# Running the second FFN product one token group behind the first, with a doubled hidden buffer

## The chip, the cores and the metric

The kernel runs on the 8 cores of one Trainium2 chip. Each core takes one of the 8 sequences of 4096 tokens, with a full copy of the weights, and no core talks to another. The time is device microseconds (us) of the slowest core. It is measured without the profiler in several executions; beside that there is one profiled execution, whose slowest core (core 6) is the one that all rows below come from, unless a row names another.

## The reference

One transformer layer in pre-norm form, x of shape (8, 4096, 1024), 8 experts of width 512, 2 of them with a gate other than zero per token:

```python
x = x + attention(layernorm(x), Wq, Wk, Wv)          # causal, one head of 1024
y = layernorm(x)
logits = cos(y, centroids) + y @ w_route.T
gates = softmax over the 2 largest of 8 logits, the others 0
h = gelu(einsum('bsd,edh->bseh', y, w1) + b1)        # all 8 experts for all tokens
expert_out = einsum('bseh,ehd->bsed', h, w2) + b2
x = x + einsum('bse,bsed->bsd', gates, expert_out)
```

## The kernel before

Each core works in three stages, one behind the other: projections (q, k, v), attention with routing, and the FFN, called stage C here. Only stage C is touched. It starts in the trace near 1190 us, and its full-size weights are loaded into one SBUF tensor `arena`: W1 in the first half (four parts, `c_gp_w1e`, L695), W2 in the second half (four parts, `c_gp_w2l`, L709), then b2 (L755). All are issued by GpSimd's queue, in this order, as soon as the attention stage no longer needs the place.

Stage C runs over 16 groups `gc` of 256 tokens. Every engine has its own queue, and the order of work in it is the order in which the Python code emits it; the engines meet at semaphores only. For one group the code before emits:

- `c_sync_g` (SyncE's queue, SP below): two loads, `ln2Tg` (normalised tokens, transposed, 512 KB, L807) and `x2g` (the residual, 1 MB, L810). Both go to buffer `gc % 2` of two. From group 2 on SP waits before them for the last first-product matmul of group gc-2 (L805) and for `out_ev` of the second tile of group gc-2 (L806), that is, for the addition that read `x2g` last.
- `c_pe_gbc` (TensorE, four pairs, L828) and `c_ve_gbc` (VectorE, L837): spread the gates of 8 experts over 128 partitions. They need `gT2`, the transposed gates.
- `c_pe_h` (TensorE, L857): 32 hidden blocks `hc` of 8 matmuls of 256 columns, 256 matmuls in all. The first waits for both loads of its group (`x2g_ld[gc]` is the count after the second one) and for the spread gates. The psum tile is one of two, so block hc waits for the GELU of block hc-2.
- `c_ac_gelu` (ScalarE, L875): GELU of each block into `hT[:, hc, :]`. `c_ve_gm` (VectorE, L884): multiplies the block by the gate of its expert, in place. The last of these is `gm_last`.
- `c_pe_w2`, once for each 128-token tile `tl` of the group (TensorE, L903 and L905, bias matmuls L908 and L911): 64 matmuls of 512 columns that read all 32 blocks of `hT`, and 2 for the bias. The first tile waits for `gm_last` of the same group and, in group 0, for W2 and b2.
- `c_ve_out` (VectorE, L922): psum plus `x2g` into `outsb`, which gives `out_ev`; `c_gp_out` (GpSimd's queue, L929): store of 512 KB.
- `emit_c_gates(gc + 1)`: two transposes on TensorE (L783) and the copy to `gT2` on VectorE (L795).

So TensorE's order before is gbc(0), h(0), w2(0), gates(1), gbc(1), h(1), w2(1), gates(2) and so on. `hT` has one buffer.

Of the kernel before, what the change touches and what calls it, by code (L numbers as in the profile page):

```python
# [19 lines left out]
BF16 = mybir.dt.bfloat16  # L20
AF = mybir.ActivationFunctionType
ALU = mybir.AluOpType
# [12 lines left out]
VOFF = 32768  # L35
# [4 lines left out]
def build(debug_taps=False):  # L40
    nc = bass.Bass("TRN2", target_bir_lowering=False)
# [21 lines left out]
    out_h = nc.dram_tensor("out", [NTOK, D], F32, kind="ExternalOutput").ap()  # L63

    V = {}

    with ExitStack() as topctx:
        E = topctx.enter_context

        arena = E(nc.sbuf_tensor("arena", [128, 65544], BF16))  # L70
# [29 lines left out]
        sPe = Ctr("sPe")  # L100
        sAc = Ctr("sAc")
        sVe = Ctr("sVe")
# [4 lines left out]
        sG = [Ctr("sG0"), Ctr("sG1")]  # L107
        sW1p = [Ctr("sW1p%d" % i) for i in range(4)]
        sW2c = Ctr("sW2c")
        sB2 = Ctr("sB2")  # L110
        sSel = Ctr("sSel")
        sF = [Ctr("sF0"), Ctr("sF1")]
# [3 lines left out]
        blk = E(nc.Block())  # L116
# [280 lines left out]
        with ExitStack() as pa2:  # L397
# [118 lines left out]
            for g2 in range(8):  # L516
# [53 lines left out]
                for tl in range(4):  # L570
                    t = 4 * g2 + tl
# [161 lines left out]
        with ExitStack() as pc:  # L733
            Ec = pc.enter_context
            gT2 = Ec(nc.sbuf_tensor("gT2", [NEXP, 2, 256], BF16))
            gbc = Ec(nc.sbuf_tensor("gbc", [128, 8, 256], BF16))
            ln2Tg = Ec(nc.sbuf_tensor("ln2Tg", [128, 2, KD, 256], BF16))
            x2g = Ec(nc.sbuf_tensor("x2g", [128, 2, 2048], F32))
            outsb = Ec(nc.sbuf_tensor("outsb", [128, 2, D], F32))
            hT = Ec(nc.sbuf_tensor("hT", [128, 32, 256], BF16))  # L740
            b2s = Ec(nc.sbuf_tensor("b2_s", [NEXP, D], BF16))
            ph = [Ec(nc.psum_tensor("ph0", [128, 512], F32)),
                  Ec(nc.psum_tensor("ph1", [128, 512], F32))]
# [25 lines left out]
            x2g_ld = [None] * 16  # L769
# [4 lines left out]
            def emit_c_gates(g):  # L774
                def c_pe_gT(pe, g=g):
                    pe.wait_ge(sVe.h, gates_done[2 * g + 1])
                    if g == 0:
                        pe.wait_ge(sVe.h, a2_ve_end)
                        pe.wait_ge(sAc.h, a2_ac_end)
                    if g >= 1:  # L780
                        pe.wait_ge(sVe.h, V["gT2cp_%d" % (g - 1)])
                    for tl in range(2):
                        mm = pe.transpose(ptG[0:8, tl * 128:tl * 128 + 128],  # L783
                                          gates_tm[:, (2 * g + tl) * 8:
                                                   (2 * g + tl + 1) * 8],
                                          ident[:])
                    V["gTtr_%d" % g] = sPe.inc(mm)
                blk.tensor(c_pe_gT)

                def c_ve_gT(v, g=g):  # L790
                    v.wait_ge(sPe.h, V["gTtr_%d" % g])
                    if g >= 2:
                        v.wait_ge(sPe.h, w2_done[2 * (g - 2) + 1])
                    V["gT2cp_%d" % g] = sVe.inc(
                        v.tensor_copy(gT2[:, g % 2, :], ptG[0:8, 0:256]))  # L795
                blk.vector(c_ve_gT)

            emit_c_gates(0)

            for gc in range(16):  # L800
# [42 lines left out]
                for hc in range(32):  # L843
                    def c_pe_h(pe, gc=gc, hc=hc):
                        if hc == 0:
                            pe.wait_ge(sG[gc % 2].h, x2g_ld[gc])
                            pe.wait_ge(sVe.h, V["gbc_cp_%d_1" % gc])
                        if hc == 1:
                            pe.wait_ge(sVe.h, V["gbc_cp_%d_2" % gc])
                        if gc == 0:  # L850
                            pe.wait_ge(sW1p[hc // 8].h, V["w1_%d" % (hc // 8)])
                        if hc >= 2:
                            pe.wait_ge(sAc.h, V["gelu_%d_%d" % (gc, hc - 2)])
                        elif gc >= 1:
                            pe.wait_ge(sAc.h, V["gelu_%d_%d" % (gc - 1, 30 + hc)])
                        for kd in range(KD):
                            mm = pe.matmul(  # L857
                                ph[hc % 2][:, 0:256],
                                arena[:, kd * 4096 + hc * 128:
                                      kd * 4096 + hc * 128 + 128],  # L860
                                ln2Tg[:, gc % 2, kd, :],
                                start=(kd == 0), stop=(kd == KD - 1))
                        V["h_%d_%d" % (gc, hc)] = sPe.inc(mm)
                        if hc == 31:
                            V["h_last_%d" % gc] = sPe.n
                    blk.tensor(c_pe_h)

                    def c_ac_gelu(s, gc=gc, hc=hc):
                        if gc == 0 and hc == 0:
                            s.wait_ge(sSl[0].h, sSl[0].n)  # L870
                            s.wait_ge(sSl[1].h, sSl[1].n)
                            s.wait_ge(sVe.h, a2_ve_end)
                        s.wait_ge(sPe.h, V["h_%d_%d" % (gc, hc)])
                        V["gelu_%d_%d" % (gc, hc)] = sAc.inc(
                            s.activation(hT[:, hc, :], ph[hc % 2][:, 0:256],  # L875
                                         AF.Gelu, bias=b1s[:, hc:hc + 1]))
                    blk.scalar(c_ac_gelu)

                    def c_ve_gm(v, gc=gc, hc=hc):
                        v.wait_ge(sAc.h, V["gelu_%d_%d" % (gc, hc)])  # L880
                        if hc == 0:
                            v.wait_ge(sVe.h, V["gbc_cp_%d_3" % gc])
                        e = hc // 4
                        V["gm_%d_%d" % (gc, hc)] = sVe.inc(v.tensor_tensor(  # L884
                            hT[:, hc, :], hT[:, hc, :], gbc[:, e, :], ALU.mult))
                        if hc == 31:
                            V["gm_last_%d" % gc] = sVe.n
                    blk.vector(c_ve_gm)

                for tl in range(2):  # L890
                    t = 2 * gc + tl

                    def c_pe_w2(pe, gc=gc, tl=tl, t=t):
                        pe.wait_ge(sVe.h, V["gm_last_%d" % gc])
                        if gc == 0 and tl == 0:
                            pe.wait_ge(sW2c.h, sW2c.n)
                            pe.wait_ge(sB2.h, V["w2b2"])
                        if t >= 2:
                            pe.wait_ge(sVe.h, out_ev[t - 2])
                        for hc in range(32):  # L900
                            lhs = hT[:, hc, tl * 128:tl * 128 + 128]
                            b = VOFF + hc * 1024
                            pe.matmul(pout[tl][:, 0:512], lhs, arena[:, b:b + 512],  # L903
                                      start=(hc == 0), stop=False)
                            pe.matmul(pout[tl][:, 512:1024], lhs,  # L905
                                      arena[:, b + 512:b + 1024],
                                      start=(hc == 0), stop=False)
                        pe.matmul(pout[tl][:, 0:512],  # L908
                                  gT2[0:8, gc % 2, tl * 128:tl * 128 + 128],
                                  b2s[0:8, 0:512], start=False, stop=True)  # L910
                        mm = pe.matmul(pout[tl][:, 512:1024],  # L911
                                       gT2[0:8, gc % 2, tl * 128:tl * 128 + 128],
                                       b2s[0:8, 512:1024], start=False, stop=True)
                        w2_done[t] = sPe.inc(mm)
                    blk.tensor(c_pe_w2)

                    def c_ve_out(v, gc=gc, tl=tl, t=t):
                        v.wait_ge(sPe.h, w2_done[t])
                        v.wait_ge(sG[gc % 2].h, x2g_ld[gc])
                        if t >= 2:  # L920
                            v.wait_ge(sF[t % 2].h, out_st[t - 2])
                        out_ev[t] = sVe.inc(v.tensor_tensor(  # L922
                            outsb[:, tl, :], pout[tl][:],
                            x2g[:, gc % 2, tl * 1024:(tl + 1) * 1024], ALU.add))
                    blk.vector(c_ve_out)

                    def c_gp_out(gp, t=t, tl=tl):
                        gp.wait_ge(sVe.h, out_ev[t])
                        out_st[t] = sF[t % 2].inc(gp.dma_start(  # L929
                            out=out_h[t * 128:(t + 1) * 128, :],  # L930
                            in_=outsb[:, tl, :]), 16)
                    blk.gpsimd(c_gp_out)

                if gc + 1 < 16:
                    emit_c_gates(gc + 1)

            def fin_sync(sync):
                sync.wait_ge(sF[0].h, sF[0].n)
# [47 lines left out]
```

## Time and profile before

| what | us |
|---|---|
| median of the executions without profiler (2 runs, 2344.96 to 2345.22) | 2345.09 |
| the profiled execution, its own time | 2323.08 |
| its span on the slowest core, core 6 | 2321.5 |
| spans of the other cores | 2307.6 to 2316.9 |
| stage C, from the last w1/w2 weight issue to the end | about 1130 |

The span is the time from the first to the last instruction of the slowest core; all sums below are made on it. TensorE is busy for 1919.1 us of it (83%). The profile's page also shows the granted TensorE clock as a share of full speed: 1.0 is 2.4 GHz and 0.5 is 1.2 GHz.

### The profile page before, as it was taken

To read this page: it belongs to the slowest core of one execution; us is meant where nothing else is said; L and a number is where in the kernel's file an instruction comes from. 1 tells how busy PE (TensorE), PEld (TensorE's weight loads), DVE (VectorE), ACT (ScalarE), POOL (GpSimd) and SP (SyncE) were. 2 spreads that over 40 slices of the span, in tenths; PEclk is the share of its full clock that TensorE was granted. 3 is DMA by queue.
4 is the path that set the end of the run, shared out by engine and by line. 5 is a ranking of instruction groups with operands and counts; after the bars stand their busy time and mean duration, and the time that the engine had idled before them with its cause. 6 is when DMAs were issued, how large, how long until landed. Compare 5 with 4: busy or idle time off the path is not lost.

```text
span 2321.5 us, 32864 instructions; the slowest of 8 cores (2307.6 to 2321.5 us)
## 1 busy us (share of the span) xinstructions
PE 1919.1 (83%) x12322; PEld 1146.4 (49%) x12448; DVE 645.5 (28%) x1654; ACT 538.8 (23%) x1204; POOL 126.8 (5%) x161
## 2 busy tenths in 40 slices
PE   2888888865777888999926499999999999999998
PEld 2666666632333334444414156555555655555554
DVE  2222222126445243241331022222222122222221
ACT  2433333321111221212002022221122222222121
POOL 0000000001111010010020000000000000000000
PEclk9999999987879999999968699999999999999999
DMA  8311111122222121121169511111110011111100
GB/s 150 80 56 55 55 55 55 37 96 91 73 100 87 46 87 65 46 73 37 46 134 161 100 37 46 46 46 46 46 46 23 34 46 37 46 46 46 46 19 19
DMA packets 41165, 142.82 MB, mean 62 GB/s; under 512 B 4114, under 2 KB 4114, under 8 KB 37938
## 3 DMA queue, kind: packets, MB, share of 16 engines
q0 software_dynamic: 25552, 73.42, 13.0%
q1 hardware_dynamic: 15458, 67.28, 9.4%
q8 instruction: 103, 1.69, 0.3%
q14 instruction: 52, 0.43, 0.1%
HBM read 113.44 MB, written 50.33 MB: 71 GB/s over the span
## 4 chain that ended last, share of the span: by engine, by line
PE 69%; DVE 12%; DMA 7%; issue 6%; ACT 3%; another core or an unknown queue 2%; DVEq 1%; POOL 0%; ACTq 0%; SPq 0%; POOLq 0%
PE ph L857 21%; PE pout L905 10%; PE psc L543 10%; PE pqk L359 10%; PE pout L903 9%; DMA x_scr<-x2b 3%; PE pctx L593 3%; PE pctx L595 3%; DMA arena<-w1s 2%; DVE x2b L616 2%; DMA wqkv<-wkT 2%; DVE stt L249 1%; DVE stt L619 1%; DVE scr L250 1%
## 5 line engine op out<-in xcount | busy, mean ns | idle before, releaser
L857 PE MATMUL ph<-ln2Tg,arena 128*128 128x256 bf16 x4096 | 495.1, 287 | 39.6 <-DMA arena<-w1s 37.5
L857 PEld LDWEIGHTS ph<-ln2Tg,arena 128*128 128x128 bf16 x4096 | 391.0, 102 | 146.6 <-issue 47.3
L905 PE MATMUL pout<-arena,hT 128*128 128x512 bf16 x1024 | 389.6, 380 | 66.5 <-DMA b_s<-b 41.1
L875 ACT ACTIVATE hT<-ph,b_s 128x256 bf16<-128x256 f32 x512 | 242.4, 473 | 848.7 <-PE ph L857 848.7
L903 PE MATMUL pout<-arena,hT 128*128 128x512 bf16 x976 | 371.5, 381 | 0.0
L359 PE MATMUL pqk<-xlnT,wqkv 128*128 128x256 bf16 x2048 | 258.2, 293 | 75.9 <-ACT qstage L377 59.0
L543 PE MATMUL psc<-qbuf,arena 128*128 128x512 bf16 x1127 | 267.8, 398 | 38.3 <-ACT probsT L556 29.9
L359 PEld LDWEIGHTS pqk<-xlnT,wqkv 128*128 128x128 bf16 x2048 | 213.5, 105 | 121.3 <-issue 80.4
L884 DVE TENSOR_TENSOR hT<-hT,gbc 128x256 bf16<-128x256 bf16 x512 | 149.6, 292 | 385.4 <-ACT hT L875 385.4
L593 PE MATMUL pctx<-arena,probsT 128*128 128x512 bf16 x504 | 199.5, 396 | 37.3 <-DVE x2b L616 37.3
L595 PE MATMUL pctx<-arena,probsT 128*128 128x512 bf16 x515 | 205.3, 399 | 21.0 <-DVE x2b L616 19.6
L543 PEld LDWEIGHTS psc<-qbuf,arena 128*128 128x128 bf16 x1152 | 116.0, 102 | 186.9 <-issue 65.1
L903 PEld LDWEIGHTS pout<-arena,hT 128*128 128x128 bf16 x1024 | 100.4, 98 | 190.1 <-issue 73.9
L922 DVE TENSOR_TENSOR outsb<-pout,x2g 128x1024 f32<-128x1024 f32 x32 | 39.2, 1224 | 493.8 <-PE pout L911 308.6
L905 PEld LDWEIGHTS pout<-arena,hT 128*128 128x128 bf16 x1024 | 100.4, 98 | 118.1 <-issue 1.6
L556 ACT ACTIVATE probsT<-psc 128x512 bf16<-128x512 f32 x144 | 84.3, 596 | 162.1 <-PE psc L543 159.8
L593 PEld LDWEIGHTS pctx<-arena,probsT 128*128 128x128 bf16 x528 | 53.1, 101 | 123.7 <-issue 69.1
L320 PE MATMUL pv<-wqkv,xlnT 128*128 128x512 bf16 x496 | 109.7, 379 | 2.8 <-DMA wqkv<-wvT 2.0
L306 DVE COPY xlnT<-ptr 128x1024 bf16<-128x1024 bf16 x32 | 20.7, 687 | 285.1 <-PE ptr L296 285.1
L598 PE MATMUL pctx<-arena,probsT 128*128 128x1 bf16 x528 | 89.2, 169 | 1.1 <-issue 0.4
L598 PEld LDWEIGHTS pctx<-arena,probsT 128*128 128x128 bf16 x528 | 53.2, 101 | 71.2 <-issue 14.4
L639 ACT ACTIVATE stt<-stt 128x1 f32<-128x1 f32 x32 | 6.5, 203 | 337.1 <-DVE stt L631 337.1
(91 smaller groups left out, 1070.7 us busy)
## 6 DMA issues: line engine op xcount, KB each, us to landing
xbuf<-x SPq DMA_DIRECT2D x32, 512.0 KB, 3.5
xr<-x SPq DMA_DIRECT2D x32, 512.0 KB, 3.6
x_scr<-x2b POOLq DMA_DIRECT2D x32, 512.0 KB, 3.7
x2g<-x_scr SPq DMA_DIRECT2D x16, 1024.0 KB, 7.6
out<-outsb POOLq DMA_DIRECT2D x32, 512.0 KB, 3.0
qt_scr<-qstage POOLq DMA_DIRECT2D x16, 512.0 KB, 3.8
qbuf<-qt_scr SPq DMA_DIRECT2D x8, 1024.0 KB, 6.7
ln2t_scr<-ln2Ts POOLq DMA_DIRECT2D x32, 256.0 KB, 3.2
```

The lines of the kernel that those rows point to most:

```text
L320: mm = pe.matmul(pv[tl][:, half * 512:(half + 1) * 512], xlnT[:, g % 2, kd, tl * 128:(tl + 1) * 128], wqkv[:, 2, kd, half * 512:(half + 1) ...
L359: mm = pe.matmul(pqk[u % 2][:, 0:256], wqkv[:, proj, kd, m * 128:(m + 1) * 128], xlnT[:, g % 2, kd, :], start=(kd == 0), stop=(kd == KD - 1))
L543: mm = pe.matmul(psc[jj % 3][:], arena[:, kd * 4096 + j * 128:kd * 4096 + j * 128 + 128], qbuf[:, g2 % 2, kd, :], start=(kd == 0), stop=(k ...
L556: s.activation(probsT[:, j, :], psc[jj % 3][:], AF.Exp, scale=1.0 / 32.0))
L593: pe.matmul(pctx[:, 0:512], lhs, arena[:, base:base + 512], start=st, stop=sp)
L595: pe.matmul(pctx[:, 512:1024], lhs, arena[:, base + 512:base + 1024], start=st, stop=sp)
L598: mm = pe.matmul(pctx[:, 1024:1025], lhs, arena[:, ONESCOL:ONESCOL + 1], start=st, stop=sp)
L857: mm = pe.matmul(ph[hc % 2][:, 0:256], arena[:, kd * 4096 + hc * 128: kd * 4096 + hc * 128 + 128], ln2Tg[:, gc % 2, kd, :], start=(kd == 0 ...
L875: s.activation(hT[:, hc, :], ph[hc % 2][:, 0:256], AF.Gelu, bias=b1s[:, hc:hc + 1]))
L884: V["gm_%d_%d" % (gc, hc)] = sVe.inc(v.tensor_tensor(hT[:, hc, :], hT[:, hc, :], gbc[:, e, :], ALU.mult))
L903: pe.matmul(pout[tl][:, 0:512], lhs, arena[:, b:b + 512], start=(hc == 0), stop=False)
L905: pe.matmul(pout[tl][:, 512:1024], lhs, arena[:, b + 512:b + 1024], start=(hc == 0), stop=False)
```

## The change

- `hT` gets a second buffer: group gc uses `hT[:, gc % 2]`. From group 2 on the first GELU of a group waits for the last second-product matmul of group gc-2.
- The second product, the addition and the store of a group are gathered in `emit_c_tail(gc)`, word for word as before but for the `gc % 2`. The loop now calls `emit_c_tail(gc - 1)` behind the first product of group gc, and `emit_c_tail(15)` once behind the loop.
- `emit_c_gates(gc + 1)` stays the last thing in the loop body.
- `c_sync_g`, `c_pe_gbc` and `c_pe_h` are not edited. Their waits are the same expressions.

TensorE's order is now gbc(0), h(0), gates(1), gbc(1), h(1), w2(0), gates(2), gbc(2), h(2), w2(1), gates(3) and so on to h(15), w2(14), w2(15).

```diff
-            hT = Ec(nc.sbuf_tensor("hT", [128, 32, 256], BF16))
+            hT = Ec(nc.sbuf_tensor("hT", [128, 2, 32, 256], BF16))
...
+            def emit_c_tail(gc):
+                for tl in range(2):
+                    t = 2 * gc + tl
+
+                    def c_pe_w2(pe, gc=gc, tl=tl, t=t):
+                        pe.wait_ge(sVe.h, V["gm_last_%d" % gc])
+                        if gc == 0 and tl == 0:
+                            pe.wait_ge(sW2c.h, sW2c.n)
+                            pe.wait_ge(sB2.h, V["w2b2"])
+                        if t >= 2:
+                            pe.wait_ge(sVe.h, out_ev[t - 2])
+                        for hc in range(32):
+                            lhs = hT[:, gc % 2, hc, tl * 128:tl * 128 + 128]
...
+                        out_ev[t] = sVe.inc(v.tensor_tensor(
+                            outsb[:, tl, :], pout[tl][:],
+                            x2g[:, gc % 2, tl * 1024:(tl + 1) * 1024], ALU.add))
...
             emit_c_gates(0)
...
+                        if hc == 0 and gc >= 2:
+                            s.wait_ge(sPe.h, w2_done[2 * (gc - 2) + 1])
                         s.wait_ge(sPe.h, V["h_%d_%d" % (gc, hc)])
                         V["gelu_%d_%d" % (gc, hc)] = sAc.inc(
-                            s.activation(hT[:, hc, :], ph[hc % 2][:, 0:256],
+                            s.activation(hT[:, gc % 2, hc, :], ph[hc % 2][:, 0:256],
...
-                            hT[:, hc, :], hT[:, hc, :], gbc[:, e, :], ALU.mult))
+                            hT[:, gc % 2, hc, :], hT[:, gc % 2, hc, :],
+                            gbc[:, e, :], ALU.mult))
...
-                for tl in range(2):
-                    t = 2 * gc + tl
-
-                    def c_pe_w2(pe, gc=gc, tl=tl, t=t):
...
+                if gc >= 1:
+                    emit_c_tail(gc - 1)
 
                 if gc + 1 < 16:
                     emit_c_gates(gc + 1)
+
+            emit_c_tail(15)
```

## Rows read from the trace of the kernel before

**Rows 1.** The page: shares of the chain that ended last, by line.
```profile
PE ph L857 21%; PE pout L905 10%; PE psc L543 10%; PE pqk L359 10%; PE pout L903 9%; DMA x_scr<-x2b 3%; PE pctx L593 3%; PE pctx L595 3%; DMA arena<-w1s 2%; DVE x2b L616 2%; DMA wqkv<-wkT 2%; DVE stt L249 1%; DVE stt L619 1%; DVE scr L250 1%
```

**Rows 2.** Chain of waits, group 0 into group 1: start us, length us, what.
```profile
1245.43 8.82 PE ph L857 x64
...
1259.65 9.10 PE ph L857 x64
1268.74 40.54 another core or an unknown queue
...
1309.80 0.63 PE pout L905
...
1340.84 0.23 PE pout L911
...
1344.81 29.82 PE ph L857 x256
```

**Rows 3.** Chain of waits, first products of groups 2 and 3.
```profile
1408.98 30.52 PE ph L857 x256
1439.58 0.48 ACT hT L875
1440.16 0.30 DVE hT L884
...
1440.92 0.38 PE pout L905
...
1473.49 30.68 PE ph L857 x256
```

**Rows 4.** Core 1, line 903: idle TensorE time, total us and times, by releaser.
```profile
  DVE hT L884: 20.5, 15
```

**Rows 5.** Timeline, joints of groups 1/2 and 2/3: start us, us, what, [idle before <-releaser].
```profile
1404.70 0.37 PE L911 MATMUL pout<-b_s,gT 8*128 8x512 bf16 x1
1405.31 1.22 DVE L922 TENSOR_TENSOR outsb<-pout,x2g 128x1024 f32<-128x1024 f32 x1 [13.23 <-PE ptG L783]
...
1406.99 0.43 SPq L810 DMA_DIRECT2D x2g<-x_scr  x1
...
1415.97 0.47 ACT L875 ACTIVATE hT<-ph,b_s 128x256 bf16<-128x256 f32 x1 [0.40 <-PE ph L857]
...
1416.84 0.47 ACT L875 ACTIVATE hT<-ph,b_s 128x256 bf16<-128x256 f32 x1 [0.40 <-PE ph L857]
...
1471.59 0.43 SPq L810 DMA_DIRECT2D x2g<-x_scr  x1
```

**Rows 6.** SP's own waits from 1340 us on: total us, times, longest.
```profile
SPq L806 <- DVE outsb L922: 486.5, 14, 73.7
```

**Rows 7.** Line 810, x2g loads: start of issue to landing, cores 6, 3, 0 in order.
```profile
DMA to landing us min/median/max: 7.5/7.6/23.1
...
DMA to landing us min/median/max: 9.7/9.9/22.8
...
DMA to landing us min/median/max: 7.1/7.3/20.5
```

**Rows 8.** DMA view from 1342, 1406 and 1471 us, 12 us each: us to landing; bytes.
```profile
x2g<-x_scr SPq DMA_DIRECT2D x1, 1024.0 KB, 8.8
...
x2g<-x_scr SPq DMA_DIRECT2D x1, 1024.0 KB, 8.3
...
DMA packets 433, 2.11 MB, mean 176 GB/s; under 512 B 48, under 2 KB 48, under 8 KB 304
```

**Rows 9.** Stretches: length, busy us by engine (PE, PEld, DVE, ACT, POOL), granted PE clock, DMA share, GB/s.
```profile
1254.30:1259.60 5.30, 0.00 (x0) 0.00 (x0) 0.34 (x2) 0.47 (x1) 0.00 (x0) 0.74 1.07 156
...
1309.30:1314.00 4.70, 4.20 (x10) 1.66 (x12) 0.00 (x0) 0.00 (x0) 0.00 (x0) 0.50 0.02 3
1314.00:1320.00 6.00, 6.00 (x27) 2.66 (x26) 0.00 (x0) 0.00 (x0) 0.00 (x0) 0.93 0.00 0
1409.00:1413.00 4.00, 4.00 (x20) 2.75 (x21) 1.22 (x3) 0.82 (x2) 0.00 (x0) 0.50 0.95 274
```

More of the change, by code:

```diff
@@ L796, in emit_c_gates, with c_ve_out, c_gp_out @@
                 blk.vector(c_ve_gT)
+            def emit_c_tail(gc):
[10 more added lines that the diff above has]
+                            lhs = hT[:, gc % 2, hc, tl * 128:tl * 128 + 128]
+                            b = VOFF + hc * 1024
+                            pe.matmul(pout[tl][:, 0:512], lhs, arena[:, b:b + 512],
+                                      start=(hc == 0), stop=False)
+                            pe.matmul(pout[tl][:, 512:1024], lhs,
+                                      arena[:, b + 512:b + 1024],
+                                      start=(hc == 0), stop=False)
+                        pe.matmul(pout[tl][:, 0:512],
+                                  gT2[0:8, gc % 2, tl * 128:tl * 128 + 128],
+                                  b2s[0:8, 0:512], start=False, stop=True)
+                        mm = pe.matmul(pout[tl][:, 512:1024],
+                                       gT2[0:8, gc % 2, tl * 128:tl * 128 + 128],
+                                       b2s[0:8, 512:1024], start=False, stop=True)
+                        w2_done[t] = sPe.inc(mm)
+                    blk.tensor(c_pe_w2)
+                    def c_ve_out(v, gc=gc, tl=tl, t=t):
+                        v.wait_ge(sPe.h, w2_done[t])
+                        v.wait_ge(sG[gc % 2].h, x2g_ld[gc])
+                        if t >= 2:
+                            v.wait_ge(sF[t % 2].h, out_st[t - 2])
+                        out_ev[t] = sVe.inc(v.tensor_tensor(
+                            outsb[:, tl, :], pout[tl][:],
+                            x2g[:, gc % 2, tl * 1024:(tl + 1) * 1024], ALU.add))
+                    blk.vector(c_ve_out)
+                    def c_gp_out(gp, t=t, tl=tl):
+                        gp.wait_ge(sVe.h, out_ev[t])
+                        out_st[t] = sF[t % 2].inc(gp.dma_start(
+                            out=out_h[t * 128:(t + 1) * 128, :],
+                            in_=outsb[:, tl, :]), 16)
+                    blk.gpsimd(c_gp_out)
@@ L888, in build @@
                     blk.vector(c_ve_gm)
-                for tl in range(2):
-                    t = 2 * gc + tl
-                    def c_pe_w2(pe, gc=gc, tl=tl, t=t):
[L894 to L932, printed above, removed]
```

## The prediction

> **What bounds the kernel now.** I first read the page's chain of work that ended last. Its largest part is TensorE on line 857, the first FFN product, 21% of the span; lines 903 and 905, the second product, add 19% [rows 1]. So stage C is TensorE's own work, and I looked for its idle places in three views. The chain of waits at the start shows group 0: after the last W1 part the first product ends at 1268.74, then TensorE waits 40.54 us for W2, and w2(0) starts at 1309.80 [rows 2]. The same view one group later shows the small hole in every group: from the last line-857 matmul over GELU, gate multiplication and issue to the first line-905 matmul, 1439.50 to 1440.92 [rows 3]. The timeline shows the other joint, from w2 to the next group: last bias matmul 1404.70, addition 1405.31 to 1406.53, next first product at 1408.98 [rows 3, 5]. Here the reader should also see SP: it issues the x2g load at 1406.99, right behind the addition [rows 5]. It has waited for that addition 14 times, with 486.5 us in all [rows 6]. Before the change that wait is harmless, since the load released here belongs to the group after next: issued at the w2(1)/h(2) joint, it is for h(3), a whole period (about 64.5 us) later.
>
> **The change part by part.**
>
> *The hole before w2.* h(gc) is now followed by w2(gc-1), whose hT was finished a whole first product ago. The hole goes 15 times (groups 1 to 15; in group 0 the wait was for W2). Core 1 counts it directly: 20.5 us in 15 times, 1.37 each [rows 4], and core 6 shows 1.42 in one case [rows 3]. I take -20.5 us. w2(15) waits for nothing either, since w2(14) of about 28 us stands ahead of it.
>
> *The wait for W2.* TensorE has gates(1), gbc(1) and h(1) to do ahead of w2(0) now. h(1) needs its own load, issued at the start of stage C with landing no later than 23.1 us after its issue [rows 7], so long done. The joint costs about 3.7 us (from 1341.07, the end of w2(0), to 1344.81), plus here one GELU and multiplication ahead of the gate copy, about 1; h(1) costs 29.82 [rows 2]. From 1268.74 that ends near 1303.3, still before 1309.80. So w2(0) starts when it did, and h(1) with its joint has vanished: -29.8 - 3.7 = -33.5 us. The cover left over is about 6 us; were W2 to come that much sooner, I would lose nothing, for all would move.
>
> *The load's release.* This is the part that costs. SP's line 806 still waits for the addition of group gc-2 before it loads group gc. That addition has moved behind h(gc-1), to the end of iteration gc-1. So the load of group gc is issued at the joint directly ahead of h(gc), not a period earlier, and h(gc) waits for both of its transfers. Queued behind the waiting line-857 matmuls are all of h(gc) and w2(gc-1), and ScalarE and VectorE with them. On SP nothing else is queued. It happens for groups 2 to 15: 14 times, as many as SP's waits in [rows 6].
>
> Its price: the issue of x2g starts at 1406.99 and h(2) now starts at 1408.98 [rows 3, 5], 1.99 later; at the next joint it is 1471.59 and 1473.49, 1.90. The landing comes 7.6 us behind the start of the issue in the median [rows 7]. I add 0.1 for the start of the matmul behind the landing, a guess. So each joint grows by 7.6 - 1.9 + 0.1 = 5.8 us. The first two loads of this kind land after 8.8 and 8.3 us [rows 8], which adds 1.2 + 0.7 = 1.9. Sum: 14 x 5.8 + 1.9 = +83.1 us. Bounds: the quickest loads on core 0 take 7.1, the median ones of core 3 take 9.9 [rows 7], so 14 x 5.3 = 74 and 14 x 8.1 = 113 us. The store of the second output tile goes out at the same moment as now, and it is in those 7.6 us already.
>
> *The clock.* The joint is long enough now for the granted clock to fall: h(2) begins at 0.50 of full speed, 1409 to 1413 [rows 9]. At full speed 8 matmuls take 0.87 us (one GELU to the next, [rows 5]), so 256 take 28.0 and h(2) with 30.52 [rows 3] loses 2.5 us to the low clock. After the change TensorE idles about 6 us more. The nearest row is the wait for the last W1 part, 5.3 us of nothing: the 64 matmuls behind it take 9.10 us [rows 2] in place of 8 x 0.87 = 7.0, a loss of 2.1. The far bound is w2(0) after 40 us of idleness: 0.50 to 1314, 0.93 to 1320 [rows 9], so low for about 5.0 us and a loss of 2.5. Another W1 part took 8.82 us [rows 2], a loss of 1.8. I take 2.1 by nearness, a change of -0.4 x 14 = -5.6 us, with bounds -10 and 0.
>
> The Trainium skill speaks against this change here: TensorE: Matmul & The Clock Gate, section "HAM oscillation — how this bites in real kernels", tells of a loop that waits for a transfer before every tile, falls to the half clock in the wait and pays the recovery each time. The trace agrees that a wait at the joint is followed by a slow start, but shows that this is paid before the change too. By the page alone one would add 14 recoveries of about 2.1 us, +29 us, and the sum would come out near +58; by the rows it is already in the 30.52 us.
>
> *Costs of nothing.* The new wait of the first GELU for w2(gc-2) was met a full iteration earlier. Access patterns keep their shapes, so ScalarE and VectorE instructions keep their length, and both have slack in each block. The 16 KB more of hT per partition cost no time. The end (w2(15), addition, store) is as before.
>
> **Sum** on the span: 2321.5 - 20.5 - 33.5 + 83.1 - 5.6 = 2345.0, that is +23.5 us. On the profiled execution's own time that is 2323.1 + 23.5 = 2346.6; on the median of the runs, 22 us above that execution, 2345.1 + 23.5 = 2368.6 us, or +1.0%.
>
> **The rivals.**
>
> *A, the loads are exposed at about 7.6 us each:* the sum above, 2368.6, chance 0.64. With the bounds of landing (7.1 to 8.8) and clock it spans 2355 to 2388.
>
> *B, the loads crowd each other.* Core 3 already has 9.9 in the median where core 0 has 7.3 [rows 7]. If this becomes the rule on the core that ends last, the joints grow by 8.1 each: 113.4 - 54.0 - 5.6 = +54, 2399 us. It counts as slower by 2% (46.9 us) from a landing of about (46.9 + 59.6)/14 + 1.8 = 9.4 us. For it: all cores are released from their W2 waits within a few us, so the loads start close together. Against it: now a late load has a consequence, it pushes its core back, so cores that collide should drift apart after one or two groups, which a hidden load cannot do. Chance 0.20.
>
> *C, the other side, not slower: the load gets the DMA engines for itself.* The sum crosses zero at about 4.1 us of exposure ((59.6 - 1.9)/14), a landing of 5.9 us. Three transfers go out together at the joint, both loads and the store of the second output tile: 2.11 MB [rows 8] in some 7.6 us, 278 GB/s. Were the load served first, the store's 0.52 MB would not stand in it: 1.59 MB at the same rate take 5.7 us, an exposure of 3.9, and 14 x 3.9 + 1.9 - 59.6 = -3, 2342 us. For it: the three are independent, and nothing fixes their shares. Against it: all three were issued in the same microsecond before as well, and the quickest load of all cores took 7.1. Chance 0.16, of which 0.04 for a gain of over 2%, which would need an exposure under about 0.8 us.
>
> The Trainium skill's DMA: Bandwidth & Descriptors, section "Measured (HBM→SBUF, 128 partitions, SWDGE, issued from GpSimd)", gives 341 GB/s for a transfer of 1 MB. An estimate by it puts the 2.11 MB at 6.2 us, the exposure at 4.4 and the sum near +4, 2349 us; the trace's own landing of 7.6 decides against it.
>
> **How the numbers follow.** A is the likeliest, so 2368.6 us. The range takes A's bounds, the top of C's way (about 2352) and B up to its centre: 2352 to 2400; what is left out is some 0.1 below and 0.1 above. About 2% is what a measurement of this kernel can tell from no change. Faster by over 2%: 0.04 (the tail of C). Slower by over 2%: 0.20 (B). Within 2%: 0.76.
>
> **What would show it.** Right: TensorE idle ahead of line 857 with the x2g or ln2Tg load as releaser, 14 times, 5 to 6 us each, some 80 us in all; no idle time ahead of the second product but one of some 6 us for W2 at about 1303 to 1309; SP's x2g issue about 6 us ahead of the first product of the same group; first product of 30 us. Wrong: if that idle time is under 60 us (C) or over 105 us (B); if h(1) ends after 1310, so that the W2 wait covers less than I count; if the first products stretch beyond 31 us, which would be the clock at the half level for longer than after the 40 us wait.

## The result and the profile after

The changed kernel takes 2363.05 us in the median of 34 executions, against 2342.95 us for the kernel before in the median of 33. The ratio is 1.0087, with a 95% interval of 1.0059 to 1.0115, so the change makes the kernel a little slower, by about 20 us; the quickest executions, 2341.84 and 2320.69 us, are 21 us apart. (The ratios leave out executions in which some cores were granted a lower clock than the others for a long stretch, so they are not always the quotient of the medians.) The profiled execution took 2351.21 us, with a span of 2349.7 us on its slowest core, core 4.

The first view is the page's list of the costliest groups of the changed kernel: busy us, mean ns of one, idle time before and its releaser (what ended the idle time). Line 902 is the first product now, line 812 is where the second product begins.

```profile
L902 PE MATMUL ph<-ln2Tg,arena 128*128 128x256 bf16 x4096 | 488.1, 284 | 123.4 <-DMA x2g<-x_scr 88.1
...
L812 PE MATMUL pout<-arena,hT 128*128 128x512 bf16 x1024 | 389.8, 381 | 7.5 <-DMA b_s<-b 7.5
```

The idle time has changed places. Ahead of the second product only 7.5 us are left, all of it the wait for W2 and b2; before, 40.54 us were spent on that wait [rows 2], and 15 holes of 1.4 us came on top [rows 3, 4]. Ahead of the first product stand 88.1 us that did not exist, and their releaser is the x2g load. The view of who waited for whom counts them (total us, times, longest); the second line is the same view for SP:

```profile
PE ph L902 <- DMA x2g<-x_scr: 88.1, 14, 7.0
```

```profile
SPq L851 <- DVE outsb L831: 955.9, 14, 74.4
```

SP still waits 14 times for the addition [rows 6], now for 955.9 us. On the eight cores TensorE's wait for x2g is 81.1 to 89.7 us, 86.3 in the mean, always 14 times.

The chain of waits (start us, us, what), from group 0 to group 2, shows the old wait shrinking and the new one arising:

```profile
1278.13 30.90 PE ph L902 x256
1309.04 7.33 another core or an unknown queue
1316.51 0.59 PE pout L812
...
1348.03 1.24 DVE outsb L831
1349.34 0.32 SPq L852
1349.71 8.23 DMA x2g<-x_scr
1357.93 0.35 issue
1358.28 30.10 PE ph L902 x256
...
1419.11 7.62 DMA x2g<-x_scr
1426.72 0.35 issue
1427.07 29.85 PE ph L902 x256
```

h(1) lies wholly ahead of W2's arrival. From then on the addition (1348.03), SP's issue and the transfer are links of the chain between one group and the next; before, none of them was [rows 2, 3].

To compare kernels without the spread of the stages ahead, I take the time from the first x2g issue to the last instruction of a core, "stage C" below, as the mean over the eight cores of the profiled execution. For core 6 of the kernel before it is 2321.5 - 1193.0 = 1128.5 us.

| kernel | stage C, us | against before |
|---|---|---|
| before | 1124.8 | |
| changed | 1148.5 | +23.7 |
| before, cores 0 to 5 alone | 1124.0 | |
| changed, cores 0 to 5 alone | 1146.1 | +22.1 |

The last two rows are there because cores 6 and 7 of the changed kernel were granted a clock of 0.81 from about 2248 us to the end of their second products. Core 7 and, for comparison, core 5 (length, busy us of PE, PEld, DVE, ACT, POOL, granted clock, DMA share, GB/s):

```profile
2250.00:2300.00 50.00, 50.00 (x266) 28.48 (x265) 7.07 (x21) 9.44 (x20) 0.53 (x1) 0.81 0.03 12
...
2250.00:2300.00 50.00, 49.88 (x349) 32.50 (x348) 10.59 (x33) 15.24 (x32) 0.53 (x1) 0.97 0.03 12
```

Their w2(14) and w2(15) together took 70 us in place of 58. The other six cores ran the same work without it, so I don't put it down to the change; it accounts for most of the distance from +22.1 to +23.7. So below, where a run is compared with the changed kernel, I add the figure of cores 0 to 5.

### The profile page after: what moved, and what is told of

It is laid out like the page before. It is cut to its first block, busy times and chain, and to the rows that moved or that the text cites. A ratio compares the mean times of both kernels' runs of the same rounds, so it can differ in the third digit from the quotient of the medians.

```text
span 2349.7 us, 33004 instructions; the slowest of 8 cores (2329.1 to 2349.7 us)
## 1 busy us (share of the span) xinstructions
PE 1940.3 (83%) x12448; PEld 1149.8 (49%) x12448; DVE 645.6 (27%) x1654; ACT 538.9 (23%) x1204; POOL 126.8 (5%) x161
## 4 chain that ended last, share of the span: by engine, by line
PE 69%; DMA 11%; DVE 10%; issue 4%; ACT 2%; another core or an unknown queue 1%; DVEq 0%; POOL 0%; SPq 0%; ACTq 0%; POOLq 0%
PE ph L902 20%; PE pqk L359 10%; PE psc L543 10%; PE pout L812 10%; PE pout L814 9%; DMA x2g<-x_scr 5%; PE pctx L593 3%; DMA x_scr<-x2b 3%; PE pctx L595 3%; PE pv L320 2%; DMA arena<-w1s 2%; DVE x2b L616 2%; DMA wqkv<-wkT 2%; DVE stt L619 1%; DVE xr L620 1%
## 5 line engine op out<-in xcount | busy, mean ns | idle before, releaser
L902 PE MATMUL ph<-ln2Tg,arena 128*128 128x256 bf16 x4096 | 488.1, 284 | 123.4 <-DMA x2g<-x_scr 88.1
L902 PEld LDWEIGHTS ph<-ln2Tg,arena 128*128 128x128 bf16 x4096 | 385.7, 101 | 228.2 <-issue 132.1
L812 PE MATMUL pout<-arena,hT 128*128 128x512 bf16 x1024 | 389.8, 381 | 7.5 <-DMA b_s<-b 7.5
L814 PE MATMUL pout<-arena,hT 128*128 128x512 bf16 x1024 | 389.5, 380 | 0.0
L359 PE MATMUL pqk<-xlnT,wqkv 128*128 128x256 bf16 x2048 | 267.4, 299 | 63.8 <-ACT qstage L377 47.8
L593 PE MATMUL pctx<-arena,probsT 128*128 128x512 bf16 x528 | 210.1, 398 | 53.4 <-DVE x2b L616 53.4
L595 PE MATMUL pctx<-arena,probsT 128*128 128x512 bf16 x528 | 212.3, 402 | 0.0
L320 PE MATMUL pv<-wqkv,xlnT 128*128 128x512 bf16 x512 | 122.1, 400 | 1.6 <-DMA wqkv<-wvT 1.6
L556 ACT ACTIVATE probsT<-psc 128x512 bf16<-128x512 f32 x144 | 84.3, 596 | 162.3 <-PE psc L543 162.3
```

Of the source, the lines that this page charges most:

```text
L320: mm = pe.matmul(pv[tl][:, half * 512:(half + 1) * 512], xlnT[:, g % 2, kd, tl * 128:(tl + 1) * 128], wqkv[:, 2, kd, half * 512:(half + 1) ...
L359: mm = pe.matmul(pqk[u % 2][:, 0:256], wqkv[:, proj, kd, m * 128:(m + 1) * 128], xlnT[:, g % 2, kd, :], start=(kd == 0), stop=(kd == KD - 1))
L556: s.activation(probsT[:, j, :], psc[jj % 3][:], AF.Exp, scale=1.0 / 32.0))
L593: pe.matmul(pctx[:, 0:512], lhs, arena[:, base:base + 512], start=st, stop=sp)
L595: pe.matmul(pctx[:, 512:1024], lhs, arena[:, base + 512:base + 1024], start=st, stop=sp)
L812: pe.matmul(pout[tl][:, 0:512], lhs, arena[:, b:b + 512], start=(hc == 0), stop=False)
```

## The experiments

| run | ratio to before (95%) | stage C, us | against before | expected |
|---|---|---|---|---|
| e1_late_load | 1.0332 (1.0263 to 1.0401) | 1202.3 | +77.5 | +77 |
| e2_no_w2_cover | 1.0200 (1.0132 to 1.0268) | 1174.7 | +49.9 | +54 to +57 |
| e3_wait_ln2_only | 0.9864 (0.9781 to 0.9946) | 1090.0 | -34.8 | -38 |
| e4_early_ln2 | 0.9723 (0.9638 to 0.9808) | 1066.5 | -58.3 | -54 |
| e5_joint_covered | 0.9347 (0.9293 to 0.9402) | 1001.7 | -123.1 | -125 |
| e6_two_hT_only | 0.9973 (0.9860 to 1.0085) | 1125.6 | +0.8 | 0 |
| e7_store_held | none | 1123.9 | -0.9 | about -4 |
| e8_spare_matmuls | 1.0005 (0.9925 to 1.0085) | 1138.7 | +13.9 | -5 to +24 |

Each diff shows the edit against the kernel that the run starts from: e1_late_load and e6_two_hT_only start from the kernel before, e4_early_ln2 from e3_wait_ln2_only, e5_joint_covered from e4_early_ln2, and the others from the changed kernel.

**The late load alone, in the old order.**

```diff
-                        sync.wait_ge(sVe.h, out_ev[2 * (gc - 2) + 1])
+                        sync.wait_ge(sVe.h, out_ev[2 * (gc - 1) + 1])
```

> The kernel before in its old order, one wait changed: the loads of group gc wait for the addition of group gc-1 in place of gc-2. This is the disputed cost alone, without the new order. Theory 1 (the late release of the load is what costs): 14 waits ahead of the first product of 5.8 us, about +83 us, less some 6 us from first products of 30.1 in place of 30.6 us, so about +77 us over the kernel before, ratio 1.033; the hole ahead of the second product stays at 1.4 us, 15 times. Rival (a clock recovery is paid on top for each wait): first products of 32 us and more, +106 us, ratio 1.045. Rival (the cost in the changed kernel comes from its order, not from the release): under +40 us, ratio under 1.017.

Measured: ratio 1.0332, stage C +77.5 us. The waits on the slowest core (total us, times, longest), and the first product's row:

```profile
PE ph L857 <- DMA x2g<-x_scr: 88.7, 14, 8.0
...
PE pout L903 <- DVE hT L884: 20.5, 15, 1.5
```

```profile
L857 PE MATMUL ph<-ln2Tg,arena 128*128 128x256 bf16 x4096 | 490.7, 285 | 123.7 <-DMA x2g<-x_scr 88.7
```

One edited wait brings the same 14 waits of the same size, with the holes of the old order still there. The release costs the same without the new order. Taken from the start and end of each group's matmuls, as the mean of cores 0 to 5, the 14 joints from w2 to the next first product are 53.6 us long together in the kernel before, 137.5 here and 137.9 in the changed kernel. The rival that added a clock recovery for each wait (+106) falls: the first products got shorter, from 495.1 us busy in the page of before to 490.7.

**The cover of W2's wait taken away.**

```diff
                         if pair == 0:
                             pe.wait_ge(sVe.h, V["gT2cp_%d" % gc])
+                            if gc == 1:
+                                pe.wait_ge(sW2c.h, sW2c.n)
+                                pe.wait_ge(sB2.h, V["w2b2"])
```

> The changed kernel with one part undone: gbc(1), and so h(1), also wait for W2 and b2, so nothing covers the wait for W2. Theory 1: the joint and h(1) are added again, +33.5 us over the changed kernel, about +54 to +57 us over the kernel before, ratio 1.023 to 1.025; a wait of about 40 us ahead of gbc(1). Rival (h(1) in the changed kernel is slowed by the W2 transfer, or its cover is worth little): less than +20 us over the changed kernel, ratio to before under 1.018.

Measured: stage C +26.2 us over the changed kernel, +28.4 on cores 0 to 5, ratio to before 1.020. The cover is the source of the gain, but the run gives back 5 to 7 us less than I had put down, and its +49.9 lies below the +54 to +57 expected. Its chain of waits:

```profile
1265.14 40.45 another core or an unknown queue
...
1307.96 29.66 PE ph L905 x256
1337.67 0.38 PE pout L814
```

From the end of the wait, 1305.6, to w2(0) are 32 us, not 33.5: the transposes and the copy of gates(1) lie ahead of the added wait. And w2(0) now follows h(1) without a stop. In this run its first tile takes 13.76 us from 1337.67 to its bias matmul; in the changed kernel, behind the 7.33 us of waiting, it takes 16.36 (1316.51 to 1332.87). That is 2.6 us more. 32 - 2.6 = 29.4, and the last 1 us, against the 28.4, is no more than what W2's arrival varies: from the first x2g issue to w2(0) it takes 113.6 us in the kernel before and 115.1 in the changed one, in the mean of cores 0 to 5. So this undoing is not the exact mirror of the cover, and I count it as confirming the place and bounding the size at 28 to 33 us.

**The first product waits only for what it reads.**

```diff
+        sL = [Ctr("sL0"), Ctr("sL1")]
...
-                    ln2g_ld[gc] = sG[gc % 2].inc(sync.dma_start(
+                    ln2g_ld[gc] = sL[gc % 2].inc(sync.dma_start(
...
-                            pe.wait_ge(sG[gc % 2].h, x2g_ld[gc])
+                            pe.wait_ge(sL[gc % 2].h, ln2g_ld[gc])
```

> The changed kernel with a semaphore of its own for each ln2Tg buffer, so that the first product waits only for the 512 KB it reads and not for the 1 MB of x2g behind it; both are still issued at the joint. Theory 1: ln2Tg lands 3.8 us after its issue, 2.4 us of that lie under the joint, 14 waits of about 1.5 us, 21 us; in all -20.5 - 33.5 + 21 - 5 = -38 us against the kernel before, ratio 0.984. Rival (the two loads and the store share the DMA engines evenly, so ln2Tg lands nearly as late as x2g, once something waits for it): waits of 4 us and more, time at or above the kernel before, ratio 1.000 or more.

Measured: ratio 0.9864, stage C -34.8 us. The waits of its slowest core:

```profile
PE ph L903 <- DMA ln2Tg<-ln2t_scr: 33.3, 14, 4.2
```

This is 2.4 us for each group on core 1, the longest of the eight; their mean is 27.9 us in all, 2.0 for each, where I had expected 1.5. A first landing of 5.84 us is seen in its chain and later ones of 3.86 and 4.66, against the 3.8 I had used. The rival of even sharing falls: ln2Tg lands after 3.4 to 3.9 us in the median on cores 0 to 5, x2g behind it after 7.2 to 7.9. Of the 86 us of waiting in the mean of the cores, 58 were for a residual that the first product does not read.

**The load of ln2Tg released a group early.**

```diff
                     if gc >= 2:
                         sync.wait_ge(sPe.h, V["h_last_%d" % (gc - 2)])
-                        sync.wait_ge(sVe.h, out_ev[2 * (gc - 2) + 1])
                     ln2g_ld[gc] = sL[gc % 2].inc(sync.dma_start(
...
+                    if gc >= 2:
+                        sync.wait_ge(sVe.h, out_ev[2 * (gc - 2) + 1])
                     x2g_ld[gc] = sG[gc % 2].inc(sync.dma_start(
```

> As the run before, and the ln2Tg load of group gc waits only for the first product of group gc-2, ahead of the x2g load's wait for the addition of group gc-2; so it is issued a whole group early, as in the kernel before. Theory 1: no wait ahead of the first products of groups 2 to 15, first products of 30.5 us, both gains of the new order left: -20.5 - 33.5 = -54 us against the kernel before, ratio 0.977. Rival (the new order has a cost of its own beside the release): a time above -35 us, ratio over 0.985.

Measured: ratio 0.9723, stage C -58.3 us, 82 us under the changed kernel (80 on cores 0 to 5). The first product, in the page's columns of costliest groups:

```profile
L904 PE MATMUL ph<-ln2Tg,arena 128*128 128x256 bf16 x4096 | 492.2, 286 | 39.1 <-DMA arena<-w1s 34.8
```

Hardly more than the W1 wait of group 0 (34.8 us) is left. The new order costs nothing of its own; both of its gains are there once the release is early. The joints are 3.8 us each, as in the kernel before, yet the first products take 30.4 us in place of 30.6; why is not shown.

**The joint covered as well.** Shown is the heart of the edit; `gT2` has three buffers here, and the gate matmuls are a function of their own.

```diff
-                    blk.tensor(c_pe_w2)
+                    if nxt is not None and tl == 1:
+                        emit_c_gbc(nxt, [0, 1, 2])
+                        blk.tensor(lambda pe, f=c_pe_w2: f(pe, lo=0, hi=16))
+                        emit_c_gbc(nxt, [3])
+                        blk.tensor(lambda pe, f=c_pe_w2: f(pe, lo=16, hi=32))
...
-                if gc >= 1:
-                    emit_c_tail(gc - 1)
-
                 if gc + 1 < 16:
                     emit_c_gates(gc + 1)
+                if gc == 0:
+                    emit_c_gbc(1, range(4))
+                else:
+                    emit_c_tail(gc - 1, gc + 1 if gc + 1 < 16 else None)
```

> The run e4_early_ln2 with the joint taken off TensorE's way as well: gates(gc+1) goes directly behind h(gc), the gate matmuls of group gc+1 stand ahead of and in the middle of the second tile of w2(gc-1), and gT2 gets a third buffer. h(gc+1) then follows w2(gc-1) without a hole. Theory 1: 15 joints of 3.9 us lose all but about 1.5 us of gate matmuls, some -35 us, and since the idle joint is gone the granted clock no longer falls, so a first product takes 28.0 us in place of 30.5: 14 x 2.5 = -35 us more. In all some -70 us against e4_early_ln2, near -125 us against the kernel before, ratio 0.946. Rival (the clock falls for another reason than the joint, such as the first product itself): first products stay at 30 us, ratio 0.962.

Measured: ratio 0.9347, stage C 64.8 us under e4_early_ln2. All eight cores lie between 999.4 and 1003.8 us. Core 5, grouped by line from 1340 us to the end, and then a stretch of 100 us (length, busy us of PE, PEld, DVE, ACT, POOL, granted clock, DMA share, GB/s):

```profile
L915 PE MATMUL ph<-ln2Tg,arena 128*128 128x256 bf16 x3562 | 393.1, 272 | 0.9 <-issue 0.2
```

```profile
1500.00:1600.00 100.00, 99.88 (x718) 64.50 (x716) 25.88 (x74) 30.36 (x64) 1.60 (x3) 1.00 0.17 54
```

TensorE is busy for 99.88 of 100 us at a granted clock of 1.00, the full 2.4 GHz, and one matmul of the first product takes 272 ns in the mean, against 287 in the page of before. With no joint in which TensorE stands still, the clock does not fall. This version beats the kernel before by 6.5%, and so the changed one by some 7.3% (0.9347 against 1.0087).

**Two hT buffers alone.**

```diff
-            hT = Ec(nc.sbuf_tensor("hT", [128, 32, 256], BF16))
+            hT = Ec(nc.sbuf_tensor("hT", [128, 2, 32, 256], BF16))
```

> The kernel before with hT doubled and indexed by gc % 2, and the old order. Theory 1: the second buffer alone frees nothing, since no engine waited for hT to come free: no change, ratio 1.000, and the hole of 1.4 us ahead of the second product stays 15 times. Rival (part of the gain comes from the buffer, since GELU no longer overwrites what the second product reads): some -10 to -20 us, ratio 0.994.

Measured: stage C +0.8 us, ratio 0.9973 with 1 inside its interval. The holes stay (core 5, waits):

```profile
PE pout L903 <- DVE hT L884: 20.5, 15, 1.5
```

The buffer is what allows the order; it gains nothing by itself.

**The store held back.** `held` is the fourth block of the first product of group gc+2, and only the second tile of a group has one.

```diff
                     def c_gp_out(gp, t=t, tl=tl, held=None):
+                        if held is not None:
+                            gp.wait_ge(sPe.h, V[held])
                         gp.wait_ge(sVe.h, out_ev[t])
```

> The changed kernel with the store of each group's second output tile (0.5 MB) held back until four blocks of the next first product are done, so that the two loads of the joint have the DMA engines to themselves. Theory 1 by its rival C's arithmetic (transfers share a fixed rate of some 278 GB/s): x2g lands after 5.7 us in place of 7.6, the 14 waits fall by 1.9 us each, -27 us against the changed kernel, ratio to before about 0.998. Rival (the landing is set by something else than the bytes of the store): landing above 7 us, ratio 1.008.

There is no ratio for this run, so I go by stage C: 24.6 us under the changed kernel, 23.4 on cores 0 to 5, where I had expected 27. The DMA view of one joint on its slowest core, and then the first product's idle time (us, times):

```profile
DMA packets 288, 1.57 MB, mean 131 GB/s; under 512 B 32, under 2 KB 32, under 8 KB 160
...
x2g<-x_scr SPq DMA_DIRECT2D x1, 1024.0 KB, 5.7
```

```profile
  DMA x2g<-x_scr: 63.2, 14
```

With 1.57 MB in place of 2.11 [rows 8] in the burst, x2g lands after 5.7 us in place of 7.6, just what the bytes say (7.6 x 1.57 / 2.11 = 5.7); the medians of the eight cores are 5.5 to 5.8. The landing of a load at the joint depends on what is issued with it. The joints became 26.2 us shorter in all, as the landing says, but the first products behind them grew from 30.1 to 30.5 us, which takes 5.8 us of it back; the cause of that is not shown.

**Spare matmuls in the wait.**

```diff
                         if hc == 0:
-                            pe.wait_ge(sG[gc % 2].h, x2g_ld[gc])
                             pe.wait_ge(sVe.h, V["gbc_cp_%d_1" % gc])
+                            if gc >= 2:
+                                for sp in range(48):
+                                    pe.matmul(ph[0][:, 0:256],
+                                              arena[:, (sp % 8) * 4096:
+                                                    (sp % 8) * 4096 + 128],
+                                              arena[:, 2048:2304],
+                                              start=True, stop=True)
+                            pe.wait_ge(sG[gc % 2].h, x2g_ld[gc])
```

> The changed kernel with 48 spare matmuls of 256 columns ahead of the wait for the load, in each of groups 2 to 15; their result is overwritten, the output is unchanged. They keep TensorE busy for some 5.3 us of the 6 us wait at full clock, or nearly 10 us at half. Theory 1 (a first product behind the wait loses 2.1 us to the low clock, because TensorE stood still): first products of 28 to 28.5 us, -20 to -28 us against the changed kernel, if the clock has come back before the spare matmuls end. If it has not, they take 8 to 9 us, the wait is overrun by some 2 us and the sum is near zero. Rival (the low clock has nothing to do with idleness): first products stay at 30.1 us.

Measured: stage C 9.8 us under the changed kernel, 7.2 on cores 0 to 5. The timed ratio, 1.0005 with an interval of 0.9925 to 1.0085, is too wide to add to that. By line on core 5 from 1340 us on, then four stretches of core 1 around one joint (columns as above):

```profile
L909 PE MATMUL ph<-ln2Tg,arena 128*128 128x256 bf16 x3584 | 395.0, 272 | 3.7 <-DMA x2g<-x_scr 3.0
...
L894 PE MATMUL ph<-arena 128*128 128x256 bf16 x672 | 103.8, 331 | 1.7 <-DVE gbc L882 1.6
```

```profile
1408.00:1411.50 3.50, 1.19 (x9) 0.63 (x9) 2.83 (x5) 0.00 (x0) 0.53 (x1) 1.00 0.15 15
1411.50:1415.00 3.50, 3.48 (x17) 2.44 (x18) 1.07 (x2) 0.00 (x0) 0.00 (x0) 0.52 0.99 284
1415.00:1418.60 3.60, 3.58 (x32) 2.97 (x30) 0.00 (x0) 0.00 (x0) 0.00 (x0) 0.99 0.75 292
1418.60:1422.00 3.40, 2.75 (x26) 2.35 (x27) 0.46 (x2) 0.95 (x2) 0.00 (x0) 1.00 0.01 4
```

The spare matmuls take the slow start on themselves, 7.4 us for 48 (103.8 / 14), and the first products come down to 395.0 / 14 = 28.2 us. The second stretch shows the spare matmuls at a granted clock of 0.52, the third at 0.99, and the first product behind them begins at 1.00. So whatever runs first behind the joint bears the low clock, about 2 us for each group. The low clock itself is still there; e5_joint_covered, with no joint, is the run without it. The spare work outlasted the load: on cores 0 to 5 the first products gained 25.6 us and the joints grew by 19.0, so about a third of the gain reached the end, in between the two outcomes I had named.

## Why the prediction was right

The forecast was +23.5 us: 2368.6 us for the timed median, 2346.6 for the profiled execution and 2345.0 for its span. Measured were 2363.05, 2351.21 and 2349.7. Stage C says +23.7 on eight cores and +22.1 on cores 0 to 5; the timed runs say about +20. That 23.7 and 23.5 agree so closely is luck, as the parts show. Those measured are means of cores 0 to 5, from the starts and ends of each group's matmuls:

| part | forecast | measured |
|---|---|---|
| the holes ahead of the second product | -20.5 | -22.7 |
| h(1) with its joint, under W2's wait | -33.5 | -33.4 |
| the 14 joints, with the late load | +83.1 | +84.3 |
| the 14 first products, groups 2 to 15 | -5.6 | -7.6 |
| start of w2(0), from the first x2g issue | 0 | +1.5 |
| sum | +23.5 | +22.1 |

- *The holes:* right. TensorE stood still for 20.5 us, and the rest is that a second product that follows at once starts some 0.13 us before the modelled end of the matmul ahead of it. Ahead of the second product nothing is left but the W2 wait.
- *The cover:* right in place and size. h(1) ended at 1309.04, and 7.33 us of the wait stood over, where I had counted on about 6. The undoing gave back 28.4 us, with reasons for most of the difference above.
- *The release:* right. The joint grew by 6.0 us where I had forecast 5.9 with the two slow first loads. The idle time ahead of the first product, 86.3 us, is not the same thing: part of it stands where the old joint had small waits. One sign was put wrong: x2g's issue stands 8 to 8.6 us ahead of the first product (1349.71 to 1358.28, 1419.11 to 1427.07), not about 6. That agrees with the forecast's own landing of 7.6.
- *The clock:* right in sign and near in size, but its reason is not confirmed. From 1340 us on, core 4 has 421.1 us in 14 first products, 30.1 each; the kernel before had 459.5 in 15, 30.6 each. I had taken the loss by nearness to a wait of like length. Yet e4_early_ln2, whose joints are no longer than before, already has 30.4, and e7_store_held with joints of 8.0 us has 30.5, so the length of the joint alone does not order them. What shortens the first product stays open. The stretches behind a wait of the changed kernel show the granted clock at half and then back:

```profile
1361.00:1362.00 1.00, 1.00 (x6) 0.74 (x5) 0.18 (x1) 0.05 (x1) 0.00 (x0) 0.50 0.00 0
1362.00:1363.00 1.00, 1.00 (x10) 0.81 (x9) 0.29 (x1) 0.43 (x1) 0.00 (x0) 0.83 0.00 0
1363.00:1364.00 1.00, 1.00 (x12) 0.82 (x10) 0.29 (x1) 0.47 (x2) 0.00 (x0) 1.00 0.00 0
```

The clock is back within the stretch from 1362, some 4 us behind the start at 1358.28. In the kernel before it was still low at 1413 with a start at 1408.98 [rows 3, 9], so the low stretch reached no less far into the first product there, although the idle time was shorter. In the mean of the 84 first products of groups 2 to 15 on cores 0 to 5 the granted clock is back 5.2 us after their start before, and 3.8 us after it now. The Trainium skill (TensorE: Matmul & The Clock Gate, "HAM oscillation — how this bites in real kernels") says that a loop that waits for a transfer before each tile starts each tile at the slow clock. The trace agrees: the stretch from 1361 is at 0.50, and e5_joint_covered shows that the low clock goes with the joint. What would have been wrong was to add it once more for a joint that had already paid it.

*Rival B, the crowding,* did not come, and the reason given against it fits the landings. Core 3 of the changed kernel, with 9.7/9.9/22.8 before [rows 7]:

```profile
DMA to landing us min/median/max: 7.4/7.6/23.0
```

In the two kernels in which nobody waits for the loads, before and e6_two_hT_only, five of sixteen cores have a median landing of 8.7 us or more. In the three in which the first product waits for x2g beside the store (the changed kernel, e1_late_load, e2_no_w2_cover) none of 24 is above 7.9. e8_spare_matmuls fits as well: its spare work hides most of the wait again, and three of its eight cores have medians of 8.8 to 9.4. That a late load moves its core out of the crowd fits all of this; the phases of the cores were not set by an experiment, so the mechanism is argued, and only the landings are shown.

*Rival C,* the load getting the DMA engines to itself, did not happen by itself either, but e7_store_held shows that its arithmetic was sound: 5.7 us.

## What to carry to other kernels

When a consumer is moved later in a pipeline, look at what its completion releases: here the addition also freed a buffer for a load, and two buffers stopped being double buffering without one line of the load being edited. A gain in one place (54 us) can be smaller than such a release (84 us), and both can be worked out from where the load is issued now, its landing time, and the work that stands between. Give each transfer its own semaphore and each buffer its own release, so that an engine waits for what it reads and no more. TensorE's idle joints cost twice here, in the gap of about 4 us and in some 2 us of slow start behind it, so closing them entirely pays more than shortening them.

## What was new about the hardware

- The slow start is paid once for a gap and hardly depends on its length: joints of 3.8 us were followed by first products of 30.6 us (before) and 30.4 (e4_early_ln2), of 5.6 by 30.5 (e3_wait_ln2_only), of 8.0 by 30.5 (e7_store_held), of 9.8 by 30.3 (e1_late_load) and 30.1 (changed kernel), and no joint by 28.3 (e5_joint_covered).
- Three transfers of one core issued together (0.5, 1 and 0.5 MB) share the DMA engines such that taking away one of 0.5 MB brings the 1 MB load from 7.6 to 5.7 us, in proportion to the bytes.
- Loads that nobody waits for can stay slow for a whole kernel on some cores (medians to 9.9 us) while the same loads, once waited for, land after 7.2 to 7.9 us on all. That the wait is the cause is argued, not shown.
